# Graph attention and mixture-of-experts kernel: the second expert weights loaded by SyncE, their upper high parts and the row stores moved to ScalarE

### What is the reference?

```python
x = x + graph_attention(layernorm(x), adj)     # 2048 x 256, 8 heads of 64, masked
h = layernorm(y + attention(y) @ Wo + bo)      # y = layernorm(x), 8 heads of 32
probs = softmax(h @ gate_W + gate_b)           # 8 experts
idx, gw = argmax(probs), max(probs)
hid = gelu(h @ W1[idx] + b1[idx])              # 256 -> 1024
x = x + (hid @ W2[idx] + b2[idx]) * gw         # 1024 -> 256
```

### Which lines change?

SyncE loads all second-set chunks to the end, behind its last attention stores and the gate vectors. GpSimd makes only low parts. It still casts the high parts of chunks 0 to 7 by transfers during the attention; the high parts of chunks 8 to 15 are now copies on ScalarE from `w_in`. ScalarE also issues the eight row stores, each behind the two tiles it normalized, and its order is: first root, four pairs of tiles, the copy of chunk 8, second root, then pairs and the copies of chunks 9 to 12 in turn, the copy of `b1`, the copies of chunks 13 to 15, and the Exp.

```diff
@@ -401,9 +401,8 @@
         s_moe_const = sem("moe_constants")
         s_w_in = [sem(f"expert_weights_in{i}") for i in range(2)]
         s_w_hi = sem("expert_weights_high")
-        s_w_in_late = [sem(f"late_expert_weights_in{i}") for i in range(2)]
         s_w_split = sem("expert_weights_split")
-        s_w2h = [sem(f"second_weights_high_in{i}") for i in range(2)]
+        s_w2h = sem("second_weights_high_in")
         s_hsum = sem("attention_residual")
         s_ln2 = sem("second_norm")
         s_normed1 = sem("first_norm_kept")
@@ -695,6 +694,8 @@
                 for qp in range(2):
                     store_head(HEADS - 1, qp)
                 load_gate_vectors()
+                for n in range(W + 2, 2 * W):
+                    load_weights(n)
 
             attention(G)
 
@@ -711,10 +712,6 @@
             second_attention()
 
 
-            for t in range(0, T, 2):
-                sp.wait_ge(s_normed[t // HALF], t % HALF + 2)
-                sp.dma_start(rows_d[t * P:(t + 2) * P, D:2 * D].rearrange("(t p) d -> p t d", p=P), ts[:, t:t + 2, :])\
-                    .then_inc(s_norm_stored, 16)
             sp.wait_ge(s_norm_stored, 16 * T // 2)
             sp.dma_start(b2_all, fW["b2"].rearrange("e d -> (e d)").partition_broadcast(P)).then_inc(s_b2_in, 16)
 
@@ -800,11 +797,6 @@
             pool.wait_ge(G.s.evac, 2 + 2 * HEADS)
             for n, w in enumerate((fwq, fwk, fwv)):
                 split_weights(w, fws[n][:, :, :, 0:D], 3 + n)
-            def load_weights(n):
-
-                dst, src = weights_of(n)
-                pool.dma_start(dst, src).then_inc(s_w_in_late[n % 2], 16)
-
             def low_part(n, hi, lo):
 
                 pool.tensor_tensor(lo, w_in[:, n % 2, :], hi, ALU.subtract).then_inc(s_w_split, 1)
@@ -820,7 +812,7 @@
             def high_in(c):
 
                 pool.dma_start(chunk(w2h, c).rearrange("p (a b) -> p a b", b=D), weights_of(W + c)[1])\
-                    .then_inc(s_w2h[c // (W // 2)], 16)
+                    .then_inc(s_w2h, 16)
 
             def base_of(t):
 
@@ -853,21 +845,14 @@
                     pool.tensor_tensor(F.o, F.acc, F.r, ALU.mult).then_inc(F.s.evac, 1)
 
             pool.wait_ge(F.s.pv, F_END)
-            for c in range(W // 2, W):
-                high_in(c)
             pool.wait_ge(F.s.den, den_no(1, F_TILES - 1) + 1)
+            pool.wait_ge(s_w2h, 16 * W // 2)
             for c in range(W):
                 n = W + c
-                if c % (W // 2) == 0:
-                    pool.wait_ge(s_w2h[c // (W // 2)], 16 * W // 2)
-                if c < 2:
-                    pool.wait_ge(s_w_in[n % 2], 16 * (n // 2 + 1))
-                else:
-                    pool.wait_ge(s_w_in_late[n % 2], 16 * (c // 2))
+                pool.wait_ge(s_w_in[n % 2], 16 * (n // 2 + 1))
+                if c >= W // 2:
+                    pool.wait_ge(s_w_hi, W + c - W // 2 + 1)
                 low_part(n, chunk(w2h, c), chunk(w2l, c))
-                if c + 2 < W:
-                    pool.wait_ge(s_w_split, n + 1)
-                    load_weights(n + 2)
 
             pool.wait_ge(s_lists, 1)
             pool.wait_ge(s_norm_stored, 16 * T // 2)
@@ -1101,14 +1086,37 @@
                 act.wait_ge(s_ln2, half * NORM_STEPS + NORM_ROOT)
                 nc.scalar.activation(std[:, h], veps[:, h], ACT.Sqrt).then_inc(s_sqrt2, 1)
 
-            for half in range(2):
-                root(half)
-                act.wait_ge(s_neg_mean, 2 + half)
-                for t in range(half * HALF, (half + 1) * HALF):
-                    nc.scalar.activation(ts[:, t, :], ts[:, t, :], ACT.Identity, bias=neg_mean[:, t:t + 1],
-                                         scale=rstd[:, t:t + 1]).then_inc(s_normed[half], 1)
+            def second_high(c):
+
+                n = W + c
+                act.wait_ge(s_w_in[n % 2], 16 * (n // 2 + 1))
+                act.wait_ge(F.s.pv, F_END)
+                nc.scalar.activation(chunk(w2h, c), w_in[:, n % 2, :], ACT.Copy).then_inc(s_w_hi, 1)
+
+            def norm_two(t):
+
+                half = t // HALF
+                for u in range(t, t + 2):
+                    nc.scalar.activation(ts[:, u, :], ts[:, u, :], ACT.Identity, bias=neg_mean[:, u:u + 1],
+                                         scale=rstd[:, u:u + 1]).then_inc(s_normed[half], 1)
+                act.wait_ge(s_normed[half], t % HALF + 2)
+                act.dma_start(rows_d[t * P:(t + 2) * P, D:2 * D].rearrange("(t p) d -> p t d", p=P), ts[:, t:t + 2, :])\
+                    .then_inc(s_norm_stored, 16)
+
+            root(0)
+            act.wait_ge(s_neg_mean, 2)
+            for t in range(0, HALF, 2):
+                norm_two(t)
+            second_high(W // 2)
+            root(1)
+            act.wait_ge(s_neg_mean, 3)
+            for n in range(4):
+                norm_two(HALF + 2 * n)
+                second_high(W // 2 + 1 + n)
             act.wait_ge(s_b1, 1)
             nc.scalar.activation(b1_cols[:, :], ps[:, 6, 0:EXPERTS * FC], ACT.Copy).then_inc(s_b1_out, 1)
+            for c in range(W // 2 + 5, W):
+                second_high(c)
             act.wait_ge(s_route, ROUTE_EXP)
             nc.scalar.activation(choice, choice, ACT.Exp).then_inc(s_route_exp, 1)
 
@@ -1577,8 +1585,7 @@
             pe.wait_ge(s_b1_out, 1)
             pe.wait_ge(s_route, ROUTE_DONE)
             pe.wait_ge(s_w_split, 2 * W)
-            for i in range(2):
-                pe.wait_ge(s_w2h[i], 16 * EXPERTS)
+            pe.wait_ge(s_w2h, 16 * EXPERTS)
             turn(0, 0)
             turn(1, 1)
             e = experts_of(0, 2)
```

### What does the profiler show before the change?

How to read it: one execution, slowest core, us unless ns; L and a number is a source line. 1 busy time by engine, 2 the same in 40 slices (tenths; PEclk the granted TensorE clock), 3 DMA queues, 4 the chain that set the end, 5 groups by cost and what they waited for, 6 DMA issues and landing times.

```text
span 1564.8 us, 33068 instructions
## 1 busy us (share of the span) xinstructions
PE 1394.2 (89%) x12654; PEld 643.2 (41%) x12655; DVE 1050.0 (67%) x2257; ACT 984.2 (63%) x1209; POOL 986.3 (63%) x508
## 2 busy tenths in 40 slices
PE   3788799999999999999989799999999987179996
PEld 1333344444444444443465133333333323167775
DVE  6477576767676767772266788888888813965654
ACT  1344688888888888889723257777777783212322
POOL 3000388888888877889700168888888898743331
PEclk9899999999999999999989699999999999679999
DMA  6787402020202021102016012222211034721100
GB/s 134 175 182 174 116 8 62 8 61 8 61 8 62 8 62 29 40 2 101 8 57 195 4 25 56 58 54 56 56 49 43 23 82 81 228 79 59 42 26 6
DMA packets 73465, 101.34 MB, mean 65 GB/s; under 512 B 34396, under 2 KB 51485, under 8 KB 72608
## 3 DMA queue, kind: packets, MB, share of 16 engines
q1 hardware_dynamic: 53216, 68.28, 16.3%
q0 software_dynamic: 15712, 26.23, 8.4%
q10 hardware_dynamic: 4384, 4.72, 0.9%
HBM read 82.50 MB, written 28.76 MB: 71 GB/s over the span
## 4 chain that ended last, share of the span: by engine, by line
PE 74%; DVE 8%; POOL 8%; DMA 4%; issue 4%; ACT 1%; SPq 0%; POOLq 0%; DVEq 0%; ACTq 0%
PE ps L1307 20%; PE ps L1406 13%; PE ps L1182 12%; PE ps L1226 6%; POOL arena L793 4%; DVE amax L1811 4%; PE ps L1240 3%; DMA arena<-in_L_ffn_W 2%; POOL arena L818 2%; PE ps L1571 2%; PE ps L1563 2%; PE ps L1490 2%; PE ps L1565 2%; PE ps L1160 1%; PE ps L1564 1%
## 5 line engine op out<-in xcount | busy, mean ns | idle before, releaser
L793 POOL TENSOR_TENSOR arena<-arena 128x1024 f32<-128x1024 f32 x208 | 491.8, 2364 | 127.8 <-ACT arena L1028 101.3
L818 POOL TENSOR_TENSOR arena<-arena 128x1024 f32<-128x1024 f32 x128 | 302.0, 2376 | 177.0 <-ACT arena L958 172.7
L1307 PE MATMUL ps<-arena 128*64 128x512 f16 (+1 forms) x3072 | 387.9, 383 | 21.1 <-DVE amax L1705 15.7
L1705 DVE CUSTOM_DVE_ANT_0 arena<-ps,arena 128x512 bf16<-128x512 f32 x512 | 340.9, 691 | 86.8 <-PE ps L1307 84.9
L1811 DVE TENSOR_REDUCE amax<-ps 128x1 f32<-128x512 f32 x512 | 334.8, 689 | 69.6 <-PE ps L1182 67.8
L958 ACT ACTIVATE arena<-ps 128x1024 f32<-128x1024 f32 x256 | 261.1, 1023 | 148.1 <-PE ps L1182 139.0
L1182 PE MATMUL ps<-arena 96*32 96x512 f16 (+1 forms) x4096 | 293.2, 390 | 17.1 <-DVE amax L1811 8.7
L1028 ACT ACTIVATE arena<-ps 128x1024 f32<-128x1024 f32 x256 | 261.2, 1020 | 63.9 <-PE ps L1307 57.7
L1307 PEld LDWEIGHTS ps<-arena 128*64 128x64 f16 (+1 forms) x3072 | 172.0, 109 | 311.6 <-issue 129.5
L1006 ACT ACTIVATE ps<-arena 128x1024 f32<-128x1024 uint8 x258 | 265.1, 1028 | 10.7 <-PE ps L1357 2.6
L1406 PE MATMUL ps<-arena 128*64 128x512 f32 x1024 | 265.2, 597 | 4.4 <-ACT arena L1028 4.1
(11 more groups left out here) (207 smaller groups left out, 1529.7 us busy)
## 6 DMA issues: line engine op xcount, KB each, us to landing
arena<-in_L_ffn_W SPq DMA_DIRECT2D x18, 512.0 KB, 3.6
arena<-in_adj POOLq DMA_DIRECT2D x16, 512.0 KB, 9.1
arena<-in_L_ffn_W POOLq DMA_DIRECT2D x14, 512.0 KB, 4.2
arena<-gnn_q SPq DMA_DIRECT2D x21, 256.0 KB, 4.8
gnn_q<-arena SPq DMA_DIRECT2D x16, 256.0 KB, 4.6
gnn_k<-arena SPq DMA_DIRECT2D x16, 256.0 KB, 5.5
gnn_v<-arena ACTq DMA_DIRECT2D x16, 256.0 KB, 5.3
arena<-gnn_v SPq DMA_DIRECT2D x8, 512.0 KB, 6.0
```

Of the source, the lines that this page charges most:

```text
L793: pool.tensor_tensor(total, first, A.p[:, n % RING, :], ALU.add).then_inc(A.s.summed, 1)
L818: pool.tensor_tensor(F.sum[:, qp, g // 2 % 2, :], tiles[0], tiles[1], ALU.add).then_inc(F.s.summed, 1)
L1307: m = pe.matmul(bank[c:c + A.dim, :], weights[:, c:c + A.dim], moving, start=start, stop=stop, skip_group_check=onto)
L1705: nc.vector.tensor_tensor_reduce(out=A.junk[:, u % 2, :], in0=bank, in1=mask_rows[:, qt, mb * BLOCK:(mb + 1) * BLOCK], scale=1.0, scalar=- ...
```

### What were the times without the change?

| what | value |
|---|---|
| time, median of 3 runs | 1566.9 us (1565.41 to 1568.73) |
| profiled execution: its own time, its span | 1566.78 us, 1564.8 us |
| busy share of the span: PE, DVE, ACT, POOL | 89%, 67%, 63%, 63% |
| last attention matmul group ends (TensorE) | 1317.6 |
| GpSimd issues its eight casting loads | 1316.45, for 6.00 us |
| GpSimd's first low part starts | 1322.40 |
| SyncE issues the gate vectors | 1323.58, 0.59 us |
| ScalarE's square roots | 1330.28 and 1339.60 |
| SyncE issues the row stores | 1332.95 to 1345.57 |

### Faster or slower?

The edit cost 0.89% of the run time.

The changed kernel takes 1584.09 us, the median of 5 runs (1580.92 to 1587.17), against 1568.73 (1565.41 to 1572.21, 5 runs) for the kernel before. The ratio is 1.0089, with a 95% interval of 1.0061 to 1.0117. It is slower, by about 14 us by that ratio (the medians alone are 15.4 us apart).

A forecast was written before the change was run, and what follows sets the result against it. ScalarE's program order was to bound the routing: Exp 28 us late, 11.5 us of stretching back, then place column 0.8 and list matmuls 7.1, gather 12 us later, expert stage unchanged. Forecast 1579 us, range 1572 to 1587.

The forecast's parts named there:

- Taking work off GpSimd can gain 1.5 us at most: Between second attention and first expert matmul: GpSimd is done at 1382.42, the slot list at 1380.20, nearly a tie.
- the bound: Ahead of the first gather: taking work off GpSimd alone gains at most about 1.5 us.
- The first of the copies holds the second square root, all eight hold the Exp, which comes 28 us late: ScalarE's program order: copies wait for weight loads, last chunk near 1372.5, Exp at 1375.5 instead of 1347.47.
- the sum: The prediction's timeline from weight loads through Exp and routing to the gather, near 1394.4, 12 us later than before.
- 11.5 us of stretching come back: VectorE from behind the Exp to the place columns: 21.5 us before, 10 with GpSimd done near 1376.
- The gather comes 12 us later: After the routing: list ready near 1393.8, first row gather near 1394.4, against 1382.42 before.
- The expert stage keeps its length: Behind the first gather: the expert stage was claimed to take as long as before.
- The place of the square root: On ScalarE: one weight copy, which waits for its load, stands ahead of the second square root; no separate size given.

### Why was the prediction right?

The main cause of the 14 us by which the kernel got slower is ScalarE's program order: the Exp that the routing needs stands behind eight weight copies, each of which needs a loaded chunk, and came 29.5 us later than before. With the same copies moved behind the Exp, and nothing else changed, the kernel took 1569.79 us, beside 1570.91 for the kernel before on the same chip, a ratio of 1.0001 (0.9977 to 1.0025). With the Exp alone (and the bias copy that TensorE waits for) moved ahead of seven of the copies and three pairs of norms it took 1570.57 us, a ratio of 1.0002 (0.9982 to 1.0022). The prediction said 1579 us, 1572 to 1587, with this as the reason; measured were 1584.09.

Point by point, times in the profiled executions counted from the end of the attention, which itself came 3.0 us later in the changed kernel:

- *Taking work off GpSimd can gain 1.5 us at most, since the slot list ends nearly with the low parts.* None of the four variants of the changed kernel was measurably faster than the kernel before. With the copies left out and the old casting loads back, GpSimd was done 5.8 us earlier than before, and the kernel was still slower, 1.0030 times (1.0014 to 1.0047). So the bound held, but even its 1.5 us weren't there: the low parts now ran beside VectorE's product behind the attention and the norm, and the slot list came 5.6 us later.
- *The first of the copies holds the second square root, all eight hold the Exp, which comes 28 us late.* It came 29.5 us later (1379.96 less 1347.47 and less 3.0). The first copy kept VectorE waiting 7.2 us for the second root. The last chunk landed at 1374.6 (1377.6 less 3.0) where 1372.5 was predicted: 0.9 of it was late before the first copy, and seven turns of buffer, copy and low part each ran 0.2 us longer than the sum had them.
- *11.5 us of stretching come back.* It was 12.2: from the sum behind the Exp to the first place column VectorE took 9.3 us instead of 21.5, since by then GpSimd was in its last low part. Another 1.9 us came back in the four place columns themselves, VectorE's last work ahead of the list matmuls, as the sum had it. Small operations that had lasted over 2 us lasted 0.2 to 0.3.
- *The gather comes 12 us later.* It came 13.3 us later. The sum was short by the 1.5 us of the Exp and long by about 0.2 in the rest.
- *The expert stage keeps its length.* Nearly: 183.7 us from the first gather to the end against 182.4. In the four variants it was 183.2 to 184.0; no run shows why.

The prediction lies 5 us under the median. That median is the profiled execution's own time, so the rows split the miss: 3.0 us were lost ahead of the attention's end, where nothing was changed, 1.3 are the sum's and 1.3 the expert stage's. (That makes 5.6; the span grew 0.3 more than the time, and the rest is rounding.) The 3.0 us are no part of what was predicted: in the four variants the attention ended from 1.7 us earlier to 5.4 us later than before, with the same program up there. Without them the change cost 14.6 us in the profiles, about the 14 of the ratio, where 12 were predicted. None of this touches the mechanism; the range held the time.

The place of the square root mattered less than the prediction's text suggested. With only its copy moved behind it the kernel took 1582.01 us, and in the profile the root came 5.1 us earlier and the Exp 2.4, so VectorE mostly waited longer for the Exp. A delay ahead of a later and longer wait is not added to it.

What the prediction did not have is a cost of the row stores and the faster low parts for the routing. In the changed kernel it did no harm, as VectorE waited 20.8 us for the Exp all the same. With all copies last it shows: the Exp still came 6.9 us later behind the attention than before. Of these, 3.6 arose up to the second root, in small operations of the norm that ran beside low parts (one of 0.17 us took 1.93, another 1.49). The other 3.3 arose from there to the Exp: 1.9 by one more such operation, on whose result the norms wait (2.08 us instead of 0.17), and 2.1 because each pair of norms takes ScalarE 1.5 us with its wait and its store instead of 1.0, less 0.7 that the Exp had waited for VectorE before. Of the 6.9 us, 3.9 were gone again by the list: 0.9 because in the kernel before VectorE took up the Exp's result only 1.3 us behind the Exp's start and here 0.4, and 3.0 in VectorE's and TensorE's work behind it. This is read from two profiles; the stores alone were not tried.

### What carries over to other kernels?

Work given to an engine that looks idle goes into its program order, so ask first what each new instruction will wait for, and then which short, needed instruction stands behind it. Here a 0.31 us Exp stood behind eight copies and cost the stage 13 us; put ahead of them it cost nothing that the times show (1.9 us in the profile), with the same work on the same engine. And where two chains end about 2 us apart, shortening one gives 2 us at most, and may lengthen the other by what it then runs beside: with the copies left out GpSimd ended 5.8 us earlier, the slot list came 5.6 us later, and the kernel was 1.0030 times as long.

### What did the runs show of the hardware?

Many VectorE operations don't run beside a GpSimd operation that reads SBUF: they end about when it does. In these traces this held for operations with two SBUF inputs (sums and products of 8 columns that take 0.17 us lasted 1.5 to 2.1 when they started inside a low part) and for most copies, casts and scalar operations with one (0.17 to 0.18 us alone, up to 2.54). It did not hold for every input in SBUF: the norm's statistics of 256 columns kept their 0.43 us beside low parts, reciprocals of 8 columns their 0.20 and reductions their 0.29. The residual sum with one input in PSUM kept its 0.41 us. The longest case is the kernel without the copies: a product of two SBUF inputs that takes 0.69 us lasted 3.47, over a low part of 2.19 us and 0.7 us into the next. GpSimd's low part is hardly touched, at 2.12 to 2.20 us in nearly all cases and 2.64 at most in these traces.

The Trainium skill ("SBUF — State Buffer", section "SBUF: two separate sides") has the two engines share a port pair under an exclusive lock that is held for the whole instruction, when a GpSimd operation meets a VectorE operation in a two-port mode, or one with two SBUF inputs while GpSimd reads SBUF. The traces agree on who is held, with 3.47 against 0.69 us for two SBUF inputs and 0.41 unchanged for one in PSUM. By the same section of the Trainium skill the one that starts first keeps the pair, and the starts in these traces don't show that: the product started at 1321.78, 0.72 us ahead of the low part and thus by more than the 0.69 us that it takes alone, and was held all the same.

The change from the weight copies to the Exp cost ScalarE 1.28 us with no gap on either side: in the changed kernel the last copy ended at 1378.65, the table load ran from 1378.66, and the Exp began at 1379.96.

The list's 32 small TensorE matmuls took 7.03 us in all six kernels, at a granted clock of 0.50 (1.2 GHz) in the 8 us around them, after 19.4 to 23.1 us in which TensorE had nothing to do. The output projection's matmuls of the kernel without the copies ran at 0.50 as well, after a wait of 4.35 us; in the kernel before, after 1.57 us, they ran at 1.00.
